# The last batch behind the last scores, by halves of its tokens

## The diff under test

Batch 7 (`LB`) gets tables of its own: its pieces begin at step 288+2, for the first 512 tokens before the second. The attention outputs of the last group are turned and divided in two halves. Of batch 6, the F1 pieces and quanta behind step 288 are placed anew, and VectorE counts the spikes of its chunks 2 and 3. What is left of batch 7 at step 302 is done in a list (`TAIL`) behind the steps. Its FFN tiles go to four slots of `e` instead of `gT`, its turned rows to `hT1`, its last residual rows to another slot of `e`. VectorE adds its residuals, normalises, squares and counts its spikes, the counts reading the sums from the four banks of `ring` with 256 columns at a time. Each block of 128 tokens is stored by itself.

```diff
-LAST = NUNIT + 54
+LAST = NUNIT + 14
+LB = B - 1
...
+NEAR = {(39, 0): ("F1", 12), (39, 1): ("F1", 13), (41, 0): ("F1", 14), (41, 1): ("F1", 15)}
+NEAR_QUANTA = {36: (0, 0, 0, 1), 37: (1, 1, 0, 1), 38: (2, 0, 3, 0), 42: (2, 2, 2, 2), 43: (2, 2, 2, 2)}
+LATE = {(2, 0): ("AT", 0), (2, 1): ("AT", 1), (4, 0): ("O", 0), (4, 1): ("O", 1), (8, 0): ("AT", 2), (8, 1): ("AT", 3),
+        (9, 0): ("T2", 0), (9, 1): ("T2", 1), (10, 0): ("O", 2), (10, 1): ("O", 3), (11, 0): ("F1", 0), (11, 1): ("F1", 1),
+        (12, 0): ("F1", 2), (12, 1): ("F1", 3), (13, 0): ("F1", 4), (13, 1): ("F1", 5)}
+
+LATE_NORM = [(5, 6), (11, 12)]
...
+TAIL = [("F1", LB, 6), ("F1", LB, 7), ("T2", LB, 2), ("T2", LB, 3)] + [("F1", LB, n) for n in range(8, 16)]
...
+    if n == NUNIT + 1:
+        return NG - 1, range(NB // 2)
+    if n % NU == OUT_AT and 0 <= g < NG:
+        return g, range(NB // 2 if g == NG - 1 else 0, NB)
...
+        last_g = [slot_of((NUNIT - 7 + c) % ES).rearrange("p (f n) -> p f n", f=NF) for c in range(4)]
+        last_x = slot_of((NUNIT - 3) % ES)[:, 0:4 * D].rearrange("p (i d) -> p i d", d=D)
+        last_acc = slot_of((NUNIT - 2) % ES).rearrange("p (i d) -> p i d", d=D)
...
+        last_h = hT1
...
+            return ring[(no // 2 + 1 + RING_NO["o", NG - 1, 1]) % 2][:, BANK * (no % 2):BANK * (no % 2) + D]
...
+        def by_vector(r, c):
+
+            return r == LB - 1 and CHUNK_END[r][c] + 1 >= PERIOD
...
+            sp.wait_ge(fin, 8 * LB)
+            sp.dma_start(gates[:, 1, :], gate_rows[LB:B, 1, :].to_broadcast([P, D])).then_inc(gate_in[1], 16)
+            for no in range(NB):
+                sp.wait_ge(last_fin, 2 * no + 2)
+                sp.dma_start(o_rows[:, LB, no, :], last_acc[:, no, :]).then_inc(last_stored, 16)
...
+            def last_sums(c):
+
+                pe.wait_ge(squared, 16 * LB + 4 * c + 4)
+                pe.wait_ge(ring_free, len(RING_NO) - (1 if c == 0 else 0))
+                for i in range(2):
+                    no = 2 * c + i
+                    if no >= 4:
+                        pe.wait_ge(last_step, STEPS * (no - 3))
+                    for f in range(NF):
+                        mm = pe.matmul(last_bank(no), last_g[c][:, f, P * i:P * i + P], w_proj[:, f, :], start=(f == 0), stop=(f == NF - 1))
+                    mm.then_inc(last_sum, 1)
+
+            for item in TAIL[:2]:
+                piece(item)
+            last_sums(0)
+            for item in TAIL[2:4]:
+                piece(item)
+            for item in TAIL[4:8]:
+                piece(item)
+            last_sums(1)
+            for item in TAIL[8:]:
+                piece(item)
+            last_sums(2)
+            last_sums(3)
...
+                if r == LB:
+                    xr = x_res[:, 2 * n:2 * n + 2, :] if n < 2 else last_x[:, 2 * n - 4:2 * n - 2, :]
+                    dve.wait_ge(res_in[n], 16 * (r + 1))
+                    piece_done(dve, *item)
+                    dve.tensor_tensor(xr, xr, x_in[:, 2 * n:2 * n + 2, :], ALU.add).then_inc(x2_ready, 1)
...
+            def last_spikes(no):
+
+                ps, a = last_bank(no), last_acc[:, no, :]
+                if no == 0:
+                    dve.wait_ge(pv_done, blocks(NUNIT + 5))
+                dve.wait_ge(last_sum, no + 1)
+                dve.tensor_scalar(a, ps, levels[0], None, ALU.is_gt).then_inc(last_step, 1)
+                for k in range(1, STEPS):
+                    dve.wait_ge(last_step, STEPS * no + k)
+                    dve.scalar_tensor_tensor(out=a, in0=ps, scalar=levels[k], in1=a, op0=ALU.is_gt, op1=ALU.add).then_inc(last_step, 1)
+                dve.wait_ge(last_step, STEPS * no + STEPS)
+                dve.tensor_tensor(a, a, gates[:, 1, :], ALU.mult).then_inc(last_fin, 1)
+                dve.wait_ge(last_fin, 2 * no + 1)
+                dve.tensor_tensor(a, a, last_res(no), ALU.add).then_inc(last_fin, 1)
...
+            last_square(6)
+            last_square(7)
+            dve.wait_ge(back_ready, B)
+            for no in range(3):
+                last_spikes(no)
+            for n in range(8, 12):
+                last_square(n)
+            last_spikes(3)
+            for n in range(12, 16):
+                last_square(n)
+            for no in range(4, NB):
+                last_spikes(no)
```

More of the change, by code:

```diff
@@ L93, in backs @@
     b = n // PERIOD
-    return [(r, n - PERIOD * (r + 1)) for r in (b - 2, b - 1) if 0 <= r < B]
+    near = [r for r in (b - 2, b - 1) if 0 <= r < LB] + ([LB] if n >= NUNIT - PERIOD else [])
+    return [(r, n - PERIOD * (r + 1)) for r in near]
 def placed(n):
@@ L107, in placed, with table_of @@
         for r, q in backs(n):
-            if (q, k) in BACK:
+            table = LATE if r == LB else NEAR if r == LB - 1 and q >= PERIOD else BACK
+            if (q, k) in table:
                 assert out[k] is None
-                kind, no = BACK[q, k]
+                kind, no = table[q, k]
                 out[k] = kind, r, no
     return out
+def table_of(r):
+    if r == LB - 1:
+        return {**{q: QUANTA[q] for q in QUANTA if q < PERIOD}, **NEAR_QUANTA}
+    return {} if r == LB else QUANTA
 def quanta(n):
@@ L118, in quanta @@
     for r, q in backs(n):
-        at = sum(sum(QUANTA[k]) for k in QUANTA if k < q)
-        for place, count in enumerate(QUANTA.get(q, ())):
+        table = table_of(r)
+        at = sum(sum(table[k]) for k in table if k < q)
+        for place, count in enumerate(table.get(q, ())):
             for no in range(at, at + count):
@@ L129, in sums_ended, with ends_of @@
     return [(r, c, i) for r, c, i, k in quanta(n)[place] if k == NF - 1]
-CHUNK_END = [max(q for q in QUANTA if sum(sum(QUANTA[k]) for k in QUANTA if k < q) < 2 * NF * (c + 1)) for c in range(4)]
+def ends_of(table):
+    return [max(q for q in table if sum(sum(table[k]) for k in table if k < q) < 2 * NF * (c + 1)) for c in range(4)]
+CHUNK_END = [ends_of(table_of(r)) for r in range(LB)]
 LN2_AT = {13: (0, 1), 14: (2, 3, 4, 5), 15: (6, 7)}
@@ L148 @@
             PIECE_NO[_piece] = len(PIECE_NO)
-EVAC_NO = {p: k for k, p in enumerate(p for p in PIECE_NO if p[0] != "O")}
+TAIL = [("F1", LB, 6), ("F1", LB, 7), ("T2", LB, 2), ("T2", LB, 3)] + [("F1", LB, n) for n in range(8, 16)]
+for _piece in TAIL:
+    PIECE_NO[_piece] = len(PIECE_NO)
+OWN_NO = {p: k for k, p in enumerate(p for p in PIECE_NO if p[0] == "O")}
+EVAC_NO = {p: k for k, p in enumerate(p for p in PIECE_NO if p not in OWN_NO)}
 QK_NO = {p: k for k, p in enumerate(sorted((p for p in PIECE_NO if p[0] == "QK"), key=PIECE_NO.get))}
@@ L161, in turned_out @@
     g = (n - OUT_AT) // NU - 1
-    return g if n % NU == OUT_AT and 0 <= g < NG else None
+    if n == NUNIT + 1:
+        return NG - 1, range(NB // 2)
+    if n % NU == OUT_AT and 0 <= g < NG:
+        return g, range(NB // 2 if g == NG - 1 else 0, NB)
+    return None
 RING_NO = {}
@@ L173 @@
         RING_NO["m", _g, _k] = len(RING_NO)
-    if turned_out(_n) is not None:
-        RING_NO["o", turned_out(_n), 0] = len(RING_NO)
+    if turned_out(_n):
+        RING_NO["o", turned_out(_n)[0], int(turned_out(_n)[1][0] > 0)] = len(RING_NO)
 def turns(n):
@@ L198, in score_slots @@
         steps.append([*begin, st[1], turn, st[2], st[3], p[1]])
+    steps.append(TAIL)
     for order in steps:
@@ L390, in build, with slot_of, last_res, last_bank @@
         first_stack = [sem("first_stack0"), sem("first_stack1")]
+        last_sum, last_step, last_fin, last_stored = (sem(n) for n in ("last_sum", "last_step", "last_fin", "last_stored"))
         back_sum, back_evac = sem("back_sum"), sem("back_evac")
+        def slot_of(k):
+            return ef[:, QH * BANK * k:QH * BANK * (k + 1)]
+        last_g = [slot_of((NUNIT - 7 + c) % ES).rearrange("p (f n) -> p f n", f=NF) for c in range(4)]
+        last_x = slot_of((NUNIT - 3) % ES)[:, 0:4 * D].rearrange("p (i d) -> p i d", d=D)
+        last_acc = slot_of((NUNIT - 2) % ES).rearrange("p (i d) -> p i d", d=D)
+        last_h = hT1
+        def last_res(i):
+            return x_res[:, i, :] if i < NB // 2 else last_x[:, i - NB // 2, :]
+        def last_bank(no):
+            return ring[(no // 2 + 1 + RING_NO["o", NG - 1, 1]) % 2][:, BANK * (no % 2):BANK * (no % 2) + D]
         def piece_done(eng, *piece):
-            if piece[0] == "O":
-                eng.wait_ge(o_evac, 4 * piece[1] + piece[2] + 1)
+            if piece in OWN_NO:
+                eng.wait_ge(own_evac, OWN_NO[piece] + 1)
             else:
@@ L405, in blocks @@
             return n - LAG_P + 1
+        def by_vector(r, c):
+            return r == LB - 1 and CHUNK_END[r][c] + 1 >= PERIOD
         def counted(r, c):
-            return (2 * STEPS - 1) * (4 * r + c) if r < B - 1 else (2 * STEPS - 1) * 4 * r + STEPS * c
+            return sum(STEPS if by_vector(k // 4, k % 4) else 2 * STEPS - 1 for k in range(4 * r + c))
         block = ctx.enter_context(nc.Block())
@@ L492, in step @@
                 for r, q in backs(n):
-                    if q == 4:
```

(119 more changed lines are left out.)

32 lines of the change are left out of this document (17 added, 15 removed).

## The program it belongs to

```python
h = _layernorm(x) * (1 + ca) + sa
x = x + ga * attention(h, Wq, Wk, Wv, Wo)     # scores, softmax of softmax, @ Wo.T + b
h = _layernorm(x) * (1 + cb) + sb
g = square(relu(h @ W_fc.T))                  # 256 -> 1024
y = g @ W_proj.T                              # 1024 -> 256
mem = 0
for _ in range(5):
    mem = 0.9 * mem + y - (mem > 1)
    spikes += mem > 1
x = x + gb * spikes / 5
```

## Baseline

| what | value |
|---|---|
| median of 3 runs | 2437.61 us (2433.52 to 2437.72) |
| the profiled execution: its time, its span | 2435.94 us, 2434.2 us |
| mean granted clock of TensorE | 0.978 |
| TensorE (PE) busy | 2239.7 us, 92% of the span |
| VectorE (DVE) busy | 1717.2 us, 71% |
| ScalarE (ACT) busy | 1544.4 us, 63% |
| GpSimd (POOL) busy | 1199.1 us, 49% |
| chain that ended last | PE 76%, DVE 10%, POOL 6%, ACT 5%, issue 2%, DMA 1% |

### One profiled run, no edit

The page is one execution under the profiler, slowest core; times in us unless marked ns, Lnnn a source line. Parts: engine busy times, 40 slices in busy tenths (PEclk is TensorE's granted clock), DMA queues, the critical chain, the costliest instruction groups (busy, mean ns, idle before and its releaser), DMA issues.

```text
span 2434.2 us, 46643 instructions
## 1 busy us (share of the span) xinstructions
PE 2239.7 (92%) x19196; PEld 1245.9 (51%) x19196; DVE 1717.2 (71%) x2034; ACT 1544.4 (63%) x2162; POOL 1199.1 (49%) x1120
## 2 busy tenths in 40 slices
PE   6788889999999999999999999999999999989857
PEld 4344334455545555465554555455554655445446
DVE  5677887778677676877777677876768766785412
ACT  2376676766667667666667666676667666667511
POOL 3143123535754457634765456544566256434654
PEclk8799999999999999999999999999999999999979
DMA  6222112311122113211223111121133101110000
GB/s 201 76 81 81 46 53 66 94 47 30 54 66 81 51 34 88 74 52 30 57 64 105 47 37 58 55 81 51 34 88 87 32 20 45 49 29 8 16 20 18
DMA packets 113808, 140.21 MB, mean 58 GB/s; under 512 B 8456, under 2 KB 86440, under 8 KB 113600
## 3 DMA queue, kind: packets, MB, share of 16 engines
q1 hardware_dynamic: 113600, 137.23, 19.8%
HBM read 74.26 MB, written 58.74 MB: 55 GB/s over the span
## 4 chain that ended last, share of the span: by engine, by line
PE 76%; DVE 10%; POOL 6%; ACT 5%; issue 2%; DMA 1%; SPq 0%; POOLq 0%; ACTq 0%; DVEq 0%
PE pv L672 10%; PE sums L662 9%; PE score L647 9%; PE ring L625 9%; PE sums L608 8%; PE score L596 8%; PE score L564 5%; PE score L547 5%; DVE e L996 4%; PE ring L703 4%; DVE negmax L979 3%; ACT e L868 2%; PE ring L628 2%; POOL below L1232 2%; PE score L650 2%
## 5 line engine op out<-in xcount | busy, mean ns | idle before, releaser
L868 ACT ACTIVATE e<-score 128x512 f32<-128x512 f32 x1152 | 672.1, 595 | 392.7 <-PE score L650 213.8
L996 DVE TENSOR_TENSOR e<-ring,e 128x1024 f32<-128x1024 f32 x576 | 680.1, 1222 | 289.5 <-PE ring L703 288.5
L979 DVE TENSOR_REDUCE negmax<-ring 128x8 f32<-128x1024 f32 x512 | 606.3, 1219 | 134.7 <-PE ring L628 131.1
L873 ACT ACTIVATE e<-e 128x2048 f32<-128x2048 f32 x288 | 548.5, 1905 | 2.3 <-DVE e L996 2.3
L647 PE MATMUL score<-q_st,k_st 112*128 112x512 bf16 (+3 forms) x1536 | 459.4, 330 | 61.8 <-ACT e L868 22.5
L625 PE MATMUL ring<-k_st,q_st 96*128 96x512 bf16 (+3 forms) x1536 | 381.6, 333 | 42.7 <-DVE e L996 18.5
L1241 POOL TENSOR_SCALAR r_p<-r_b,ab 128x256 bf16<-128x256 f32 x96 | 90.2, 940 | 560.9 <-DVE r_b L1002 520.7
L672 PE MATMUL pv<-e,v 128*17 128x512 f32 (+3 forms) x3072 | 313.4, 496 | 0.0
L1220 POOL TENSOR_TENSOR gT<-gT 128x512 f32<-128x512 f32 x128 | 135.5, 1063 | 359.1 <-ACT gT L847 359.1
L608 PE MATMUL sums<-w_proj,gT 128*128 128x256 f32 x1024 | 294.9, 398 | 17.4 <-ACT n L854 8.8
L662 PE MATMUL sums<-e,d_ones 128*32 128x256 f32 x4608 | 304.4, 382 | 2.0 <-ACT e L868 0.7
(11 more groups left out here) (133 smaller groups left out, 2620.1 us busy)
## 6 DMA issues: line engine op xcount, KB each, us to landing
q_st<-q_parts SPq DMA_DIRECT2D x31, 768.0 KB, 6.0
k_st<-k_parts SPq DMA_DIRECT2D x31, 768.0 KB, 8.6
q_parts<-qk_p SPq DMA_DIRECT2D x30, 384.0 KB, 2.5
k_parts<-qk_p SPq DMA_DIRECT2D x28, 384.0 KB, 2.6
x_in<-in_x SPq DMA_DIRECT2D x8, 1024.0 KB, 5.8
x_res<-in_x SPq DMA_DIRECT2D x32, 256.0 KB, 4.2
out<-acc SPq DMA_DIRECT2D x32, 256.0 KB, 2.2
q_parts<-qk_p SPq DMA_DIRECT2D x30, 256.0 KB, 2.9
```

The source lines that it names most:

```text
L868: act.activation(e[:, n % ES, hh, :], score[SCORE_SLOT["st", n, hh][0]][:, :], ACT.Exp, scale=DK ** -0.5).then_inc(e1_done, 1)
L873: act.activation(v, v, ACT.Exp).then_inc(e2_done, 1)
L979: dve.tensor_reduce(negmax[:, hh, 8 * t:8 * t + 8], slot[:, :].rearrange("p (a n) -> p a n", n=P), AX_X, ALU.max, negate=True).then_inc(ri ...
L996: dve.tensor_tensor(v, ring[no % 2][:, :].rearrange("p (i n) -> p i n", i=2), v, ALU.mult).then_inc(ring_free, 1)
```

## Forecast, written ahead of the run

TensorE's remaining work was taken to bound the end: 75 us from 2305 to 2380, plus 7 us of waits and about 6 us for last block and store, span 2393, plus 3 gives 2396 us; range 2383 to 2412.

## Timing with the edit

The edit saved 1.8% of the run time.

| | time, us | against the kernel before |
|---|---|---|
| kernel before | 2437.6 (2433.52 to 2437.72) | |
| changed kernel | 2392.53 (2391.63 to 2393.62) | ratio 0.982, 95% interval 0.9806 to 0.9834 |

What follows compares the result with a forecast made beforehand.

Steps and rivals of the forecast that it cites:

- The cause: Behind the last scores: TensorE waits for GpSimd's counts of batch 6 holding batch 7's residual rows; a 10.52 us issue piece.
- The halves: Last batch: half its tokens are turned and projected while the last products run; no separate size given.
- TensorE's work as the bound: Behind the products ending by 2305 us: TensorE's remaining work sets the end, 75 us, to 2380.
- FFN pieces and blocks of sums: TensorE's tail: 18 FFN pieces take 31 us, ten blocks of sums 35 us.
- turns and outputs: TensorE's tail: outputs, turns, two O pieces and last products together take about 9 us.
- the waits: TensorE's tail: waits at the second half's outputs, the norm and the score banks, estimated at 7 us.
- VectorE keeps up: Last batch's blocks: seven VectorE operations take 2.9 us a block, below TensorE's 3.47 us.
- The drain: Behind TensorE's end: only VectorE's last block and the store remain, about 6 us.
- The clock: Tail: TensorE's dense work is granted full speed; a clock low for part of it was a reason for the range's upper end.
- The slower kernel that I named: Tail: half-by-half waits keep TensorE at the lower clock, 75 us become 150, end about 2465 us; chance of slower 0.02.

## Looking back

### Why the prediction came true

Forecast were 2396 us within 2383 to 2412; measured 2392.5 us against 2437.6, and 2394.0 us on a second occasion.

- *The cause.* I said that the kernel before waits, behind its last scores, for GpSimd's counts of batch 6 and for the residual rows that they held. That is the main cause of the gain: from 2280 us to the end the kernel lost 43.7 us, and 27.3 of them are two waits. TensorE stood still for 21.57 us before batch 7's normalised rows came, nearly half of its 46.1 us without work behind 2280 us, and for 6.28 us before the bank of sums was free; in the changed kernel the first is gone and the second is 0.56 us. With batch 7's residual rows alone taken off GpSimd and the last of them given a buffer of their own, the kernel before fell from 2437.0 to 2423.4 us and the wait to 7.86 us; with the counts alone moved to VectorE it fell from 2438.3 to 2423.3 us, that wait to 13.31 us, and the wait for the bank to 0.56. The two overlap in that one wait, so their gains don't add up. Giving the counts back to GpSimd in the changed kernel made the stretch behind the scores only 2.4 us longer, 1.3 of them by the wait for the bank, as batch 7's rows don't wait for it any more.
- *The halves.* I said that they start the last batch early. Done for all tokens at once, with the rest of the change kept, the stretch behind the scores is 13.2 us longer and the time 2406.3 us: not because TensorE lacks work between the last products, but mainly because the norm then stands bare (5.73 us idle) and the turns and the eight FFN pieces behind it run at the lower clock for a while (16.92 against 14.08 us for the pieces).
- *TensorE's work as the bound.* I added up 75 us of it from 2305 us on, and 7 us of waits, so 2387 us. It ended at 2385.1 us: the 79.8 us hold 2.4 us of waits (0.56, 0.24, 0.38 and 1.19) and 77.4 us of work. FFN pieces and blocks of sums were priced rightly (31.7 and 35.0 us for my 31 and 35), turns and outputs about 2 us too low, the waits (7 us, an estimate) by nearly 5 us too high. That the sum came so near is in part luck: these errors have opposite signs.
- *VectorE keeps up.* I took 2.9 us for a block of 128 tokens, seven operations at 0.42 us. The last block shows 3.2 us (2385.14 to 2388.32), since each operation waits for the one before: 0.02 us of issue in the chain and 0.43 us of work. Against TensorE's 3.45 us a block the margin was 0.3 us, not 0.6. It held: VectorE waits 0.28 us for TensorE before each of the last blocks. The chain that ended last, at its end:

```profile
2385.14 0.44 DVE e L1195
2385.58 0.02 issue
2385.60 0.43 DVE e L1198
...
2387.90 0.42 DVE e L1202
```

- *Four banks.* My forecast took them for granted. With one bank and the counts still read in place, TensorE waits 2.35 to 2.45 us before each of five blocks, the stretch behind the scores is 17.8 us longer and the time 2412.4 us. That is what reading in place would cost without them, and not a part of the gain: the kernel before copied each block out with ScalarE, and TensorE waited 0.56 us for the copy where it waited only for that. The Trainium skill, page "VectorE: DVE Perf Modes", section "Rules for kernel authors", lets a kernel either read a matmul's output directly or copy it first if many operations follow. No run sets the two ways against each other here; the rows give their prices. The first comparison of 256 columns from the bank took 0.42 us, as long as one of 512 columns of the copy (0.42 to 0.43 us), so it is the one that gains from a copy. The four that also add took 0.43 us for 256 columns from the bank, and the same kind of operation took 0.42 us for 256 columns from SBUF; for 512 columns of the copy it took 0.70 us. So their gain from the copy lies only in the wider operation: five counts of 512 columns are 3.2 us from the copy and 4.3 us from the banks, which the changed kernel pays on VectorE in return for no copy by ScalarE (0.38 us for 256 columns).
- *The drain.* I gave 6 us for the last block and its store. From TensorE's end to the end of the span it is 5.4 us (2385.1 to 2390.5), against 9.1 us before (2425.1 to 2434.2). From the span to the time I added 3 us; it is 1.8 us (2390.5 and 2392.3).
- *The clock.* I expected full speed as long as the work is dense, and named a tail at the lower level as the way to a slower kernel. The granted clock was 1.00 from 2310 to 2370 us, where the kernel before had 0.89 and 0.60. This part of the gain is at most 7.3 us: TensorE's busy time behind 2280 us fell from 108.07 to 100.78 us at the same work. The sum had it only inside its prices at full speed. The slower kernel that I named doesn't add up by my own terms: from 2305 us, 150 us of work, 7 of waits, 6 behind them and 3 more give 2471 us, not 2465; no run came near it.

The traces of the two kernels alone part the 43.7 us like this: 21.57 us of the long wait, 5.7 of the bank's, 3.7 of the drain, 5.4 of shorter waits and 7.3 of TensorE's busy time. What stays open is how the 45 us split by cause. The two single cures brought 14 to 15 us each, and they overlap; what the halves, the new order of FFN pieces and sums, and the shorter drain add to them was taken out of the changed kernel or read from it, and no run put the halves alone into the kernel before. A single bank with ScalarE's copy in the new order wasn't tried either.

### What to carry to other kernels

Where a pipeline ends, look for the buffer that the last item shares with the one before it: what is free in the middle of the kernel is bare time at the end. Here TensorE waited for normalised rows 0.6 us in all before 2276 us, with seven batches done, and 21.57 us in the one tail. The wait is cured from either side, by freeing the buffer sooner or by having another one, and the buffers of finished stages lie idle there. Then lay the last item out in parts, so that one part's serial stage (here a norm, which costs 5.7 us of idle time when it stands bare) runs under another's matmuls; the idle time saved brings a little more than itself, since matmuls behind a long gap run at the lower clock: behind 5.7 us without work, eight FFN pieces took 16.92 us for 14.08, and behind gaps of 2.4 us two blocks of five took over 5 us for 3.72. A forecast for such a tail is the dense engine's work at full-speed prices, plus the waits, plus the drain.

### What the runs showed of the hardware

VectorE was held up by GpSimd. The changed kernel's timeline, both engines:

```profile
2311.66 0.15 DVE L1073 SCALAR_TENSOR_TENSOR ln_b<-mv,rstd 128x4 f32<-128x4 f32 x1
2311.70 1.26 POOL L1461 TENSOR_TENSOR acc<-acc,gates 128x512 f32<-128x512 f32 x1
2311.85 1.14 DVE L1076 TENSOR_TENSOR ln_b<-ln_b,rstd 128x4 f32<-128x4 f32 x1
2313.02 0.17 DVE L1078 TENSOR_SCALAR ln_b<-ln_b 128x4 f32<-128x4 f32 x1
2313.05 1.27 POOL L1463 TENSOR_TENSOR acc<-acc,x_res 128x512 f32<-128x512 f32 x1
2313.22 1.11 DVE L1080 TENSOR_TENSOR rstd<-ln_b,rstd 128x4 f32<-128x4 f32 x1
```

The two multiplications of four columns (L1076 and L1080) take 0.16 us each in the second half's norm, where GpSimd is idle. Here they took 1.14 and 1.11 us, and ended within 0.03 us of GpSimd's operations (2312.99 and 2312.96; 2314.33 and 2314.32). The Trainium skill, page "SBUF — State Buffer", section "Who interferes with whom", says that VectorE shares one pair of ports with GpSimd, that the pair is an exclusive lock, and that a second input from SBUF comes through it; by that rule, the trace agrees. It cost 1.9 us in the norm of the first half, which wasn't on the chain here.

The operation with one tensor input, at 2313.02, took 0.17 us, but it started in the gap between two of GpSimd's. With the counts given back to GpSimd in the changed kernel, the same operation took 1.13 us in the second half's norm and ended with GpSimd's (2340.55 and 2340.53), so one input is no protection:

```profile
2339.25 1.28 POOL L1461 TENSOR_TENSOR acc<-acc,gates 128x512 f32<-128x512 f32 x1
2339.42 1.13 DVE L1078 TENSOR_SCALAR ln_b<-ln_b 128x4 f32<-128x4 f32 x1
```

GpSimd is slower at comparisons than at sums. 512 columns compared from SBUF took it 1.49 us and VectorE 0.42 to 0.43 us; 512 columns added took it 1.26 us and VectorE 0.69. A chunk of counts was nine operations and 12.1 us there (five of 1.49, four of 1.16), and five operations and 3.2 us on VectorE (0.42 and four of 0.70). The Trainium skill, page "GPSIMD Engine Reference", section "4.1 Engine selection", puts operations with two inputs at about twice VectorE's time and those with one near line rate: the first holds (1.8 times), the second doesn't in this trace (3.5 times), and the measurement decides.
